# Two sides for the columns of p1 in an ODE stage, each next seed on the side that is not being read

### What is the reference?

```python
def f(y):
    h = tanh(y @ W1.T + b1)
    h = tanh(h @ W2.T + b2)
    return h @ W3.T + b3

def _rk4_step(y, dt):
    k1 = f(y)
    k2 = f(y + dt / 2 * k1)
    k3 = f(y + dt / 2 * k2)
    k4 = f(y + dt * k3)
    return y + dt * (k1 + 2 * k2 + 2 * k3 + k4) / 6

# dt = 1 / 511, one step between two tokens, 511 steps
```

### What does the change do?

Each block of p1 gets two sides of 32 columns. Stage e reads side e % 2; the seed of the next product and that product itself go to the other side. `product` takes the side as an argument, and p2 always uses side 0. The copy of p1 to `r` is left out in stage 3. The seed in stages 0 and 3 takes p1's sums directly out of PSUM; in stages 1 and 2 it takes `r[:, 3]`, which was copied in stage 0. The wait for the stage's own copy ahead of each seed goes. Both sides are cleared once ahead of the loop.

```diff
-    PADS = 7
+    PADS, SIDE = 7, 32
...
-        step = dict(u1=4 * G, h1=8 * G, lo1=4 * G, u2=4 * G, h2=8 * G, lo2=4 * G, copied=4, seed1=4, seed2=4, base=6, hsum=3, hist=1)
+        step = dict(u1=4 * G, h1=8 * G, lo1=4 * G, u2=4 * G, h2=8 * G, lo2=4 * G, copied=3, seed1=4, seed2=4, base=6, hsum=3, hist=1)
...
-        wide = lambda x: x[:, 0:PADS * B].rearrange("p (a b) -> p a b", b=B)
-        sums = lambda x: x[:, :, 0:B]
+        wide = lambda x, side: x[:, SIDE * side:SIDE * side + PADS * B].rearrange("p (a b) -> p a b", b=B)
+        sums = lambda x, e=0: x[:, :, SIDE * (e % 2):SIDE * (e % 2) + B]
...
-        def product(pe, w, e, out, W, H, L, high, low, done):
+        def product(pe, w, e, out, side, W, H, L, high, low, done):
...
-                    ins = times_loaded(pe, wide(out[:, m]), weights, H[:, :, columns], left[m] == 0)
+                    ins = times_loaded(pe, wide(out[:, m], side), weights, H[:, :, columns], left[m] == 0)
...
-                    ins = times_loaded(pe, wide(out[:, m]), weights, L[:, :, columns], left[m] == 0)
+                    ins = times_loaded(pe, wide(out[:, m], side), weights, L[:, :, columns], left[m] == 0)
...
-                    ins = pe.matmul(x[:, m, 0:PADS * B], W2[:, 0, m, 0:P], zero[:], start=True, stop=True)
+                    ins = pe.matmul(x[:, m, 0:2 * SIDE], W2[:, 0, m, 0:P], zero[:], start=True, stop=True)
...
-                        product(pe, w, e, p2, W2, H1, L1, "h1", "lo1", "u2")
-                        product(pe, w, e, p1, W13, H2, L2, "h2", "lo2", "u1")
+                        product(pe, w, e, p2, 0, W2, H1, L1, "h1", "lo1", "u2")
+                        product(pe, w, e, p1, (e + 1) % 2, W13, H2, L2, "h2", "lo2", "u1")
...
-                                    sg.up(act.activation(mb(cols(x, q)), sums(p1[:, q[0]:q[-1] + 1]), ACT.Tanh, scale=factor[c]), "h1")
+                                    sg.up(act.activation(mb(cols(x, q)), sums(p1[:, q[0]:q[-1] + 1], e), ACT.Tanh, scale=factor[c]), "h1")
...
-                        before = r[:, (e + 3) % 4, :]
-                        sg.up(dve.tensor_copy(mb(before), sums(p1)), "copied")
-                        wait(dve, "copied", e + 1, w)
                         if e < 3:
-                            seed = dve.scalar_tensor_tensor(out=sums(p1), in0=mb(r[:, 3, :]), scalar=(1.0 / 3.0, 1.0 / 3.0, 1.0 / 6.0)[e], in1=mb(hb[:]), op0=ALU.mult, op1=ALU.add)
-                        else:
+                            sg.up(dve.tensor_copy(mb(r[:, (e + 3) % 4, :]), sums(p1, e)), "copied")
+                        if e in (1, 2):
+                            wait(dve, "copied", 1, w)
+                        if e == 3:
                             wait(dve, "base", 6, w)
-                            seed = dve.scalar_tensor_tensor(out=sums(p1), in0=mb(r[:, 2, :]), scalar=2.0, in1=mb(base[:]), op0=ALU.mult, op1=ALU.add)
+                        begin = mb(r[:, 3, :]) if e in (1, 2) else sums(p1, e)
+                        seed = dve.scalar_tensor_tensor(out=sums(p1, e + 1), in0=begin, scalar=(1.0 / 3.0, 1.0 / 3.0, 1.0 / 6.0, 2.0)[e],
+                                                        in1=mb(base[:] if e == 3 else hb[:]), op0=ALU.mult, op1=ALU.add)
                         sg.up(seed, "seed1")
```

More of the change, by code:

```diff
@@ L743, in flow @@
         wb3, hb = sb("wb3", [P, KH]), sb("hb", [P, NV])
-        r, y1, b2s, zero = sb("r", [P, 4, NV]), sb("y1", [P, NV]), sb("b2s", [P, NV]), sb("zero", [P, PADS * B], F16)
+        r, y1, b2s, zero = sb("r", [P, 4, NV]), sb("y1", [P, NV]), sb("b2s", [P, NV]), sb("zero", [P, 2 * SIDE], F16)
         third, minus, twice, base = sb("third", [P, NV]), sb("minus", [P, NV]), sb("twice", [P, NV]), sb("base", [P, NV])
```

### What does the profiler show before the change?

One profiled execution on the slowest core, in us unless ns is written; L12 is line 12 of the kernel. 1 busy time (PEld: TensorE's weight loads), 2 busy tenths in 40 slices (PEclk: granted clock), 3 DMA queues, 4 the chain that ended last, 5 costly groups with the idle time before them and its releaser, 6 DMA issues. The chain is left out here.

```text
span 7214.5 us, 415632 instructions
## 1 busy us (share of the span) xinstructions
PE 6469.6 (90%) x201629; PEld 5894.7 (82%) x164833; DVE 3419.0 (47%) x16946; ACT 2998.5 (42%) x18258; POOL 1224.4 (17%) x5227
## 2 busy tenths in 40 slices
PE   7884899999999999999999999999999996648885
PEld 3221899999999999999999999999999994437774
DVE  5544444344434444444434443444344444459996
ACT  3341333333333333333333333333333332348885
POOL 1000122222222222222222222222222220010001
PEclk7885899999999999999999999999999997668887
DMA  1000000100010001000100010000100000013331
GB/s 52 1 15 15 28 5 5 46 5 5 5 46 5 5 5 46 5 5 5 46 5 5 5 37 14 5 5 5 46 5 5 5 25 3 0 69 127 127 127 68
DMA packets 44987, 187.45 MB, mean 26 GB/s; under 512 B 7155, under 2 KB 27318, under 8 KB 33030
## 3 DMA queue, kind: packets, MB, share of 16 engines
q1 hardware_dynamic: 38662, 145.18, 5.3%
q0 software_dynamic: 4480, 15.38, 0.6%
HBM read 122.93 MB, written 37.62 MB: 22 GB/s over the span
## 5 line engine op out<-in xcount | busy, mean ns | idle before, releaser
L842 PEld LDWEIGHTS <-W 128*128 128x128 f16 x159432 | 5042.8, 96 | 186.6 <-issue 158.3
L829 PE MATMUL p<-H,W 128*128 128x28 f16 x130816 | 5080.7, 175 | 105.4 <-issue 76.2
L829 PE MATMUL p<-L,W 128*128 128x28 f16 x65408 | 4429.5, 175 | 30.2 <-issue 26.1
L1015 DVE TENSOR_TENSOR L<-h,H 128x8 f16<-128x8 f32 x8176 | 1372.0, 168 | 2990.8 <-ACT h L940 1773.3
L940 ACT ACTIVATE H<-p 128x8 f16<-128x8 f32 x4088 | 723.3, 177 | 1609.5 <-PE p L829 1606.2
L948 ACT ACTIVATE H<-p 128x8 f16<-128x8 f32 x4088 | 722.8, 177 | 1588.3 <-PE p L829 1372.9
L940 ACT ACTIVATE h<-p 128x8 f32<-128x8 f32 x4088 | 703.1, 172 | 0.0
L948 ACT ACTIVATE h<-p 128x8 f32<-128x8 f32 x4088 | 702.8, 172 | 0.0
L803 POOL TENSOR_TENSOR twice<-r 128x16 f32<-128x16 f32 x511 | 109.4, 214 | 2224.6 <-DVE r L1024 2224.6
L1461 PE MATMUL e_ph<-e_FX,e_W 128*128 128x256 f32 x1656 | 385.7, 397 | 89.8 <-DVE e_FX L1657 89.8
L1461 PEld LDWEIGHTS e_ph<-e_FX,e_W 128*128 128x128 f32 x1656 | 330.8, 201 | 143.2 <-issue 94.2
(11 more groups left out here) (376 smaller groups left out, 4187.6 us busy)
## 6 DMA issues: line engine op xcount, KB each, us to landing
e_W<-w_scaled SPq DMA_DIRECT2D x23, 2304.0 KB, 10.0
e_W<-w_scaled SPq DMA_DIRECT2D x23, 1152.0 KB, 5.2
raw_f<-in_spline SPq DMA_DIRECT2D x21, 1024.0 KB, 6.8
w_scaled<-raw_f SPq DMA_DIRECT2D x7, 2304.0 KB, 8.7
w_scaled<-raw_f SPq DMA_DIRECT2D x7, 1152.0 KB, 11.2
raw<-in_spline POOLq DMA_DIRECT2D x3, 1024.0 KB, 6.8
rows_in<-zeros POOLq DMA_DIRECT2D x4, 768.0 KB, 11.9
e_xs<-rows_in SPq DMA_DIRECT2D x12, 256.0 KB, 5.7
```

The costliest lines, as they stand in the source:

```text
L829: return pe.add_instruction(mybir.InstMatmult(name=nc.get_next_instruction_name(), engine=pe.engine, ins=[pe.lower_ap(x), pe.lower_ap(weig ...
L842: pe.ldweights(weights)
L1015: sg.up(dve.tensor_tensor(cols(L[:, 0], GROUPS[n]), cols(h, GROUPS[n]), cols(H[:, 0], GROUPS[n]), ALU.subtract), f"lo{layer}")
```

### What were the times without the change?

| What | Value |
|---|---|
| Time, median of 3 runs | 7176.35 us (7171.4 to 7182.97) |
| The profiled execution: its time, its span | 7216.26 us, 7214.5 us |
| TensorE busy (matmul) in the span | 6469.6 us, 90% |
| VectorE, ScalarE, GpSimd busy | 3419.0 us, 2998.5 us, 1224.4 us |
| First and last tanh of the ODE stage's loop | 758.7 us, 5983.7 us |
| Granted TensorE clock, 2500 to 2600 us | 1.00 |
| Granted TensorE clock, 2950 to 3050 us | 0.95 |
| Granted TensorE clock, mean of 2000 to 2750 us | 0.98 |

### What was expected?

The prediction took TensorE's issue rate, 25 ns per matmul, to bound the ODE stage, broken only by late seeds. Removing these, 1690 x 0.05 = 85 us off, gave 7092 us, with a range of 7060 to 7140.

### What happened to the run time?

About level: a run takes 0.36% less time than it did.

| | Median | Range | Runs |
|---|---|---|---|
| Before | 7171.44 us | 7163.73 to 7182.97 | 7 |
| After | 7148.33 us | 7133.96 to 7159.98 | 7 |
| Ratio | 0.9964 | 95% interval 0.9950 to 0.9977 | |

The change takes about 25 us off (23 us between the medians, 0.36% or 26 us by the ratio), where 84 us were forecast. The profiled execution after is the one of 7148.33 us, with a span of 7146.5 us.

The account below looks back on a forecast made before the run.

Parts of the forecast that it names:

- The seed of p1, its next start value, is what the first tanh of p2 waits for, not the product: ODE stage, start of an evaluation's second product: the seed comes last, by some 0.05 us, after waiting for the copy.
- It happens in about 1690 of 2044 evaluations and costs 0.05 us each, 85 us in all: First tanh of p2, count read from TensorE's idle records: about 1690 of 2044 evaluations late, 1690 x 0.05 = 85 us off.
- Without the wait the seed is early enough in every stage: Seed on VectorE: 0.11 us earlier in stages 0 to 2, 0.20 us in stage 3, both above the 0.05 us needed.
- TensorE then keeps its unbroken rate of 2.40 us for each evaluation, and the sum is the 85 us: ODE stage: work of TensorE and ScalarE and the evaluation's other half stay as they are, so all 85 us are gained.
- It would end slower if the denser TensorE were granted a lower clock: ODE stage: 0.95 clock throughout, 0.07 us more in each of 1690 evaluations, about 7295 us; chance of slower 0.04.

### Why the predicted gain was too high

The kernel became faster for the reason that was given, but by 25 us instead of 84, because two thirds of the time won at one point of each evaluation were lost again at others. That point is the first matmul of the product into p1: in the kernel before it came 64 ns on average after the matmul ahead of it, where 25 ns is the steady distance, and what is above 25 ns is called its late start here. With both kernels traced on one chip, 78 us of late starts went; 36 us came back as more pauses of TensorE while it waits for its instructions, and 15 us as a wait for data that had been hidden behind the late start. With the small rest that leaves 28 us in the stage by the traces and 25 us in the time of the kernel (7123.06 to 7098.16 us).

Point by point:

- *The seed of p1, its next start value, is what the first tanh of p2 waits for, not the product.* Right. In the kernel before, the tanh starts 266 ns after the matmul that ends the first half of the product into p2 (median); after the change 211 ns, the same as on the other half of the evaluation, where no seed is late. With the wait for the copy put back into the changed kernel in stages 0 to 2, the product's start was late again in these stages (53 to 62 ns after the matmul ahead) and on time in stage 3 (25 ns).
- *It happens in about 1690 of 2044 evaluations and costs 0.05 us each, 85 us in all.* The count is close, the size a little high. The rows give 0.07 less 0.025 us, which is 0.045 and not 0.05, and so 76 us. In the trace that the forecast was read from, the late starts are 0.042 us each and sum to 69.2 us; in two other traces of the kernel before they sum to 72.7 and, on the chip where both kernels were traced, to 78.1 us.
- *Without the wait the seed is early enough in every stage.* Right: the seed starts 0.08 us after the copy instead of 0.20 us, and the late starts of the whole stage sum to 0.0 us.
- *TensorE then keeps its unbroken rate of 2.40 us for each evaluation, and the sum is the 85 us.* This step failed. It took the rest of TensorE's time as fixed, because in the rows it read TensorE issues without a break between late starts. Over the whole stage it does not: after each 256 instructions it may pause, and without the late starts the pauses grew from 96.8 to 132.4 us. In the profile of the kernel before the pauses stood as idle time by "issue", and the prediction put them at nothing, as if they were independent of the late starts. The wait of the product into p1 for a low part, the second loss told below, grew by another 14.6 us. The two groups of matmuls in that profile (busy us, mean ns, idle us before them and what ended most of it):

```profile
L829 PE MATMUL p<-H,W 128*128 128x28 f16 x130816 | 5080.7, 175 | 105.4 <-issue 76.2
L829 PE MATMUL p<-L,W 128*128 128x28 f16 x65408 | 4429.5, 175 | 30.2 <-issue 26.1
```

- *It would end slower if the denser TensorE were granted a lower clock.* That did not come: the granted clock was 0.98 to 0.99 over stretches of 700 us of the stage in both kernels on the same chip.

Why the pauses grow: TensorE takes a block of 256 instructions (some 115 loads and 141 matmuls, 16,384 bytes) in about 3.5 us, and the next block has not always arrived by then. The late start of every product into p1 gave the supply some 0.04 us in every evaluation of 2.45 us (median). Four things show that the pauses belong to this supply and yield to slack. Most of them (190 of 253 in the kernel before, 407 of 461 after) lie at one and the same place of every 256 instructions, taken here for the border between two blocks. Pauses end 1.24 to 1.65 us after the end of an instruction packet, and no border that TensorE reached over 1.7 us after a packet had a pause; such borders became rarer with the change, 134 of 1393 in place of 527. With the seed made 0.2 us later in the kernel before, the late starts grew by 427 us, the pauses fell from 196 to 70 us, and the time rose by 302 us only. And without late starts, the pauses rose from 96.8 to 132.4 us, 208 pauses more. The Trainium skill, "Runtime: NRT & Kernel Launch", section "Instruction fetch mechanics", says that instructions are refilled in blocks of 16 KiB, 256 instructions each, and that the cost of crossing such a boundary is mostly hidden. The traces agree on the block, and most crossings are hidden here too; but at some 14 ns for an instruction (1.20 us for 87) 190 of 1393 crossings paused before and 407 after, which sums to 85 and 128 us.

The second loss: each tanh is split into a high and a low part, and the first matmul of the product into p1 that needs the low part of the second half of p2's tanh now comes 32.6 ns after the one ahead of it, where it was 25.5 ns, 7 ns in each of 2044 evaluations. That low part is made by VectorE behind the second tanh, a chain of its own, which the late start had covered: with the seed made 0.2 us later the wait was 0.1 us in all. The product into p2, whose start is never late, shows the same wait in both kernels (16.1 and 13.9 us).

No run changed the supply of instructions alone, so the link between the slack and the pauses rests on the packets' times and on the runs with more and with less slack. How much comes back is less sure: with the wait for the copy kept in three of four stages, 22 us of late starts went and only 3 us came back as pauses, where the share of the whole change would give some 10 us. These are single traces, and such a difference is within their spread. That the chips differ in the same quantity fits: the unchanged kernel took 7211 us on one chip with 196 us of pauses and 7123 us on another with 97 us. Its late starts were 72.7 and 78.1 us.

### What carries over to other kernels?

When an engine that sets the pace is relieved of a small regular wait, look for the other waits of the same engine, however short: what was hidden in the regular wait, or was fed during it, comes back. Add up the distances between the engine's starts by place, since idle times under the profile's limit of 0.15 us are not listed and a busy share of 90% tells nothing of them, and treat the idle time listed as "issue" as a rival for the gain, not as a constant. Trace both kernels on the same chip before a change of half a per cent is explained.

### What did the runs show of the hardware?

- TensorE's supply of instructions can be the limit in a long stretch of short matmuls: in the two traces from one chip one packet of 16,384 bytes every 3.5 us, each of about 1.0 us by its record (medians of 1001 and 998 ns), and pauses at the border of its 256 instructions. Of 1393 such borders in each trace, 527 and 134 came over 1.7 us after the end of the latest packet, and none of these had a pause.
- For the same kernel the pauses differ by 99 us between two chips, beside 88 us between its times there. The mean time of an instruction packet differed little, 1090 ns on the slower chip and 1056 ns on the faster.
- A VectorE instruction on 128 x 16 numbers that waits for the end of the one ahead starts 0.20 us after it, and 0.08 us after it without the wait: on such sizes the wait is over half of the distance.
